# Gate logits of a two-layer mixture-of-experts block as extra columns of its projection and convolution matmuls

## The edit

The layer norm ahead of a gate only subtracts a mean and scales a row, and a scale doesn't move the order of its logits. The gate weights are centred once (a matmul by identity minus 1/128), so the logits of the unnormed rows are a linear function of x. They are built as extra columns: the projection's weights get 16 columns, proj_w times the centred weights, and the back-transposing identity gets 8. The residual's own part comes from gate matmuls on the transposed, normed input of each mixer, times its deviation. Each tile's sum then carries its logits, and the top two are found tile by tile in the attention loop and the convolution loop. The routing loses its norm, transposes, gate matmuls and top two at its head; it starts with the one-hot. Statistics are aggregated beside the rank matmuls, the deviation scales the gap, and ScalarE writes the normed rows, which go to the token table in two halves. The softmax of the two values moves into the expert loop.

```diff
-for _name, _n in (("q_w", C), ("k_w", C), ("v_w", C), ("ds_w", 4 * C), ("proj_w", C), ("pw_w", C), ("wg", E0), ("wr", E1),
+for _name, _n in (("q_w", C), ("k_w", C), ("v_w", C), ("ds_w", 4 * C), ("pw_w", C), ("wg", E0), ("wr", E1),
                   ("dw_w", TAPS), ("q_b", 1), ("k_b", 1), ("ds_b", 1), ("ln_w", 1), ("ln_b", 1), ("dw_b", 1), ("pw_b", 1),
-                  ("bn_g", 2), ("bn_b", 2), ("bn_m", 2), ("bn_v", 2)):
+                  ("bn_g", 2), ("bn_b", 2), ("bn_m", 2), ("bn_v", 2), ("proj_b", 1), ("proj_w", C)):
     COLS[_name] = (_at, _at + _n)
     _at += _n
 NCOL = _at
-
-
-def program(nc, x_tok, cols, rows, w01, wo, w1, w2, b1, b2, out):
+CE = C + E0
...
-        xin = sb("xin", [P, NT, C])
-        col = sb("col", [P, NCOL])
+        xin = sb("xin", [P, NT, CE])
+        col = sb("col", [P, NCOL + 2 * E0])
+        proj_o_sb = sb("proj_o_sb", [P, C])
...
-        ident = sb("ident", [P, P])
+        ident_wr = sb("ident_wr", [P, P + E1])
+        ident = ident_wr[:, 0:P]
+        centre = sb("centre", [P, P])
+        proj_b_all = sb("proj_b_all", [P, P])
+        w_gate = sb("w_gate", [P, E0 + E1])
...
-        kept = qT[:].rearrange("p (s b c) -> p s b c", s=2, b=BATCH)
+        kept1 = qT[:, 0:BATCH * C].rearrange("p (b c) -> p b c", b=BATCH)
+        kept2 = sb("kept2", [P, BATCH, C + E1])
...
             for m in range(2):
-                sp.wait_ge(rows_norm, NT * (m + 1))
-                sp.dma_start(tokens[m].rearrange("(t p) c -> p t c", p=P), xn[:]).then_inc(tokens_out[m], 16)
+                for hf in range(2):
+                    tiles = slice(hf * 4, hf * 4 + 4)
+                    sp.wait_ge(rows_norm, NT * m + 4 * (hf + 1))
+                    sp.dma_start(tokens[m].rearrange("(t p) c -> p t c", p=P)[:, tiles, :], xn[:, tiles, :]).then_inc(tokens_out[m], 16)
...
+            pool.wait_ge(ident_made, 1)
+            nc.gpsimd.tensor_scalar(centre[:], ident[:], -1.0 / C, None, ALU.add).then_inc(centre_made, 1)
...
+            nc.gpsimd.tensor_scalar(proj_b_all[:], ident[:], 0.0, c_("proj_b"), ALU.mult, ALU.add).then_inc(bias_made, 1)
...
-                pool.wait_ge(tokens_out[m], 16)
+                pool.wait_ge(tokens_out[m], 32)
...
+            act.wait_ge(w_gate_mm, 1)
+            nc.scalar.copy(w_gate[:], bank[2][:, 0:E0 + E1]).then_inc(w_gate_done, 1)
+            nc.scalar.copy(ident_wr[:, P:P + E1], bank[2][:, E0:E0 + E1]).then_inc(w_gate_done, 1)
             act.wait_ge(xn_tr, 1)
             nc.scalar.copy(xnT[:, 0:512], bank[0][:]).then_inc(xnT_lo, 1)
+            act.wait_ge(proj_g_mm, 1)
+            nc.scalar.copy(col[:, NCOL:NCOL + 2 * E0], bank[3][:, 0:2 * E0]).then_inc(proj_g_done, 1)
...
                 ln_std(2 + 2 * m)
-                act.wait_ge(rows_tr, 2 * m + 1)
-                nc.scalar.copy(xnT[:, 0:512], bank[0][:]).then_inc(rowsT_lo, 1)
+                act.wait_ge(shift_done, m + 1)
+                for t in range(NT):
+                    nc.scalar.activation(xn[:, t, :], (x1, x3)[m][:, t, 0:C], ACT.Identity, bias=shift[:, t:t + 1], scale=rstd[:, t:t + 1]).then_inc(rows_norm, 1)
                 act.wait_ge(gap_done, m + 1)
                 nc.scalar.activation(egap[:], gap[:], ACT.Exp).then_inc(egap_done, 1)
...
+            for b in range(BATCH):
+                nc.scalar.copy(xnT[:, b * HW:(b + 1) * HW], bank[(0, 1, 6, 7)[b]][:, 0:HW]).then_inc(x2_nat, 1)
...
+            def first_two(t, x, E):
+
+                lg = x[:, t, C:C + E]
+                link(nc.vector.max(top[:, t, :], lg))
+                step(nc.vector.max_index(top_i[:, t, :], top[:, t, :], lg))
...
+                    if i == 3:
+                        xg = xres[:, :, C:CE]
+                        dve.wait_ge(x_gate_mm, 1)
+                        link(nc.vector.tensor_tensor(xg, bank[7][:, 2 * P:2 * P + NT * E0].rearrange("p (t e) -> p t e", e=E0),
+                                                     std[:].unsqueeze(2).broadcast_to([P, NT, E0]), ALU.mult))
+                        dve.wait_ge(proj_g_done, 1)
+                        nc.vector.tensor_tensor(xg, xg, col[:, NCOL + E0:NCOL + 2 * E0].unsqueeze(1).broadcast_to([P, NT, E0]), ALU.add).then_inc(x_gate_done, 1)
...
-                    nc.vector.tensor_tensor(x1[:, t, :], bank[6 + t % 2][:, P:2 * P], xres[:, t, :], ALU.add).then_inc(x1_tile, 1)
+                    if t == 0:
+                        dve.wait_ge(x_gate_done, 1)
+                    nc.vector.tensor_tensor(x1[:, t, :], bank[6 + t % 2][:, P:P + CE], xres[:, t, :], ALU.add).then_inc(x1_tile, 1)
                     if t >= 1:
                         dve.wait_ge(x1_tile, t)
-                        row_stats(t - 1, x1[:, t - 1, :])
-
-            def route(m, src):
+                        row_stats(t - 1, x1[:, t - 1, 0:C])
+                        first_two(t - 1, x1, E0)
+
+            def route(m):
 
                 E, nb = EXP[m], NBLK[m]
-                layernorm(2 + 2 * m, NT, src, tile_row, rows_norm)
-                dve.wait_ge(rows_tr, 2 * m + 2)
-                nc.vector.tensor_copy(xnT[:, 512:1024], bank[1][:]).then_inc(rowsT_hi, 1)
-                dve.wait_ge(logit_mm, m + 1)
-                lg = bank[2][:, 0:NT * E].rearrange("p (t e) -> p t e", e=E)
-                for t in range(NT):
-                    step(nc.vector.max(top[:, t, :], lg[:, t, :]))
-                settle()
-                nc.vector.tensor_tensor(gap[:], top[:, :, 1], top[:, :, 0], ALU.subtract).then_inc(gap_done, 1)
-                for t in range(NT):
-                    step(nc.vector.max_index(top_i[:, t, :], top[:, t, :], lg[:, t, :]))
                 settle()
                 link(nc.vector.tensor_copy(idx_f[:].rearrange("p (t k) -> p t k", k=TOPK), top_i[:, :, 0:TOPK]))
                 dve.wait_ge(tables_made, 1)
@@ -585,17 +615,20 @@
                                         ALU.is_equal).then_inc(onehot_done, 1)
                 dve.wait_ge(onehot_done, m + 1)
 
-                dve.wait_ge(egap_done, m + 1)
-                link(nc.vector.tensor_scalar_add(den[:], egap[:], 1.0))
-                link(nc.vector.reciprocal(gap[:], den[:]))
-                step(nc.vector.tensor_copy(gates[:, :, 0], gap[:]))
-                step(nc.vector.tensor_tensor(gates[:, :, 1], gap[:], egap[:], ALU.mult))
-
+                for t in range(NT):
+                    last = nc.vector.bn_aggr(mv[:, t, :], stats[:, t, :])
+                last.then_inc(var_done, 1)
+                link(nc.vector.tensor_tensor(gap[:], top[:, :, 1], top[:, :, 0], ALU.subtract))
                 dve.wait_ge(rank_mm, m + 1)
                 incl_, pl = incl[:, 0:E, :], place[:, :, 0:E]
...
                 link(nc.vector.tensor_tensor_scan(incl_.rearrange("p e g -> p (e g)"), all_ones[:, 0:NG * E], bank[4][:, 0:NG * E],
                                                   0.0, ALU.mult, ALU.add))
+                dve.wait_ge(std_done, 3 + 2 * m)
+                dve.wait_ge(var_done, 3 + 2 * m)
+                link(nc.vector.reciprocal(rstd[:], std[:]))
+                nc.vector.scalar_tensor_tensor(out=shift[:], in0=mv[:, :, 0], scalar=-1.0, in1=rstd[:], op0=ALU.mult, op1=ALU.mult).then_inc(shift_done, 1)
+                nc.vector.tensor_tensor(gap[:], gap[:], rstd[:], ALU.mult).then_inc(gap_done, 1)
                 link(nc.vector.tensor_tensor(pl, bank[3][:, 0:NG * E].rearrange("p (g e) -> p g e", e=E), incl_.rearrange("p e g -> p g e"), ALU.add))
...
+            def answer_gates(m):
+
+                dve.wait_ge(egap_done, m + 1)
+                link(nc.vector.tensor_scalar_add(den[:], egap[:], 1.0))
+                link(nc.vector.reciprocal(gates[:, :, 0], den[:]))
+                step(nc.vector.tensor_tensor(gates[:, :, 1], gates[:, :, 0], egap[:], ALU.mult))
+                settle()
...
-                nc.vector.scalar_tensor_tensor(out=kept[:, stage, b, :], in0=amax[:, stage, b:b + 1].broadcast_to([P, C]), scalar=threshold,
+                nc.vector.scalar_tensor_tensor(out=(kept1, kept2)[stage][:, b, :], in0=amax[:, stage, b:b + 1].broadcast_to([P, (C, C + E1)[stage]]), scalar=threshold,
...
                 if 0 <= i - 2 < BATCH:
-                    judge(1, i - 2, h2, relu2, PW_THRESH, ident[:], keep2)
+                    judge(1, i - 2, h2, relu2, PW_THRESH, ident_wr[:], keep2)
                 if 0 <= i - 3 < BATCH:
                     b = i - 3
+                    if b == 0:
+                        dve.wait_ge(x2_gate_mm, 1)
+                        nc.vector.tensor_tensor(x2[:, :, C:C + E1], bank[1][:, 320:320 + NT * E1].rearrange("p (t e) -> p t e", e=E1),
+                                                std[:].unsqueeze(2).broadcast_to([P, NT, E1]), ALU.mult).then_inc(x2_gate_done, 1)
+                        dve.wait_ge(x2_gate_done, 1)
                     dve.wait_ge(back_mm, b + 1)
-                    nc.vector.tensor_tensor(x3[:, 2 * b:2 * b + 2, :], bank[b % 2][:, 0:2 * P].rearrange("p (t c) -> p t c", t=2),
```

(108 more changed lines are left out.)

4 lines of the change are left out of this document (2 added, 2 removed).

## The program it belongs to

```python
x = x + L0_conv(ln_c(x))            # attention with 8 heads, keys from a stride-2 convolution, out @ proj_w.T + proj_b
t = to_tokens(x)
t = t + L0_ffn(ln_t(t))             # 16 experts, top 2
x = from_tokens(t)
x = x + L1_conv(ln_c(x))            # depthwise 3x3, batch norm, relu, prune; pointwise, batch norm, relu, prune
t = to_tokens(x)
t = t + L1_ffn(ln_t(t))             # 8 experts, top 2

def L0_ffn(x):
    gate_logits = x @ wg
    top_vals, top_idx = top_k(gate_logits, 2)
    top_w = softmax(top_vals)
    for e in range(16):
        h = silu(x @ w0[e]) * (x @ w1[e])
        out += dense_w[..., e:e + 1] * (h @ wo[e])
def ln_t(v):                        # ln_c is the same over the channels of an image
    return (v - mean(v, -1)) / sqrt(var(v, -1) + eps)
```

## The kernel as it stood

| | |
|---|---|
| time, median of 3 runs | 244.18 us (243.66 to 246.31) |
| the profiled execution: its own time, its span | 245.74 us, 244.0 us |
| busy share of the span: PE, PE loads, DVE, ACT, POOL | 71%, 59%, 54%, 32%, 31% |
| chain that ended last, by engine | PE 57%, DVE 20%, DMA 10%, issue 5%, ACT 3%, POOL 3% |
| starts of the score matmul (L815) in the attention loop, by the chain | 38.01, 40.59, 43.07, 45.54 us |
| VectorE in the attention loop, mean of one: L544, L547, L553, L556, L561, L477 | 690, 691, 203, 291, 282, 281 ns |
| write of the token table, issue to landing | 2.9 us |
| one ScalarE copy of 128x128 out of PSUM (L412) | 265 ns |
| slot table done (L616), by the chain: first and second routing | 72.04, 176.96 us |

### Profiler output for the unedited kernel

One profiled execution on the slowest core, in us unless ns is written; L12 is line 12 of the kernel. 1 busy time (PEld: TensorE's weight loads), 2 busy tenths in 40 slices (PEclk: granted clock), 3 DMA queues, 4 the chain that ended last, 5 costly groups with the idle time before them and its releaser, 6 DMA issues.

```text
span 244.0 us, 4084 instructions
## 1 busy us (share of the span) xinstructions
PE 173.8 (71%) x1140; PEld 145.2 (59%) x1140; DVE 130.9 (54%) x498; ACT 77.0 (32%) x202; POOL 75.7 (31%) x102
## 2 busy tenths in 40 slices
PE   0158769968148899999950499655477999999910
PEld 0143447757024899999840168444226999998910
DVE  2854678854892244545432999975941222321236
ACT  0301644553002344332230022421005565565600
POOL 3790000000007771037673000000067732554610
PEclk9999999996557799999995589955557999999965
DMA  6970000002005877677315100002048664561043
GB/s 202 389 308 0 0 1 3 0 1 86 0 4 180 260 222 224 190 197 244 107 54 147 36 4 0 0 0 86 0 124 271 187 192 145 163 176 34 33 155 125
DMA packets 15844, 27.76 MB, mean 114 GB/s; under 512 B 2376, under 2 KB 7120, under 8 KB 15312
## 3 DMA queue, kind: packets, MB, share of 16 engines
q1 hardware_dynamic: 13776, 23.32, 30.0%
q0 software_dynamic: 2048, 4.20, 5.9%
HBM read 23.83 MB, written 3.67 MB: 113 GB/s over the span
## 4 chain that ended last, share of the span: by engine, by line
PE 57%; DVE 20%; DMA 10%; issue 5%; ACT 3%; POOL 3%; DVEq 0%; SPq 0%; POOLq 0%; ACTq 0%
PE bank L885 21%; PE bank L900 13%; DMA xblk<-tokens,slot_tok 4%; PE bank L815 3%; PE bank L922 3%; PE bank L853 3%; PE bank L833 3%; PE bank L773 2%; DMA ysel<-answers 2%; DVE work L609 2%; DVE xn L488 2%; DMA col<-cols 2%; DMA answers<-ysort,slot_pair 2%; DVE ysel L678 2%; DVE stats L477 2%
## 5 line engine op out<-in xcount | busy, mean ns | idle before, releaser
L343 POOL DMA_INDIRECT xblk<-tokens,slot_tok x32 | 30.6, 956 | 109.9 <-DVE slot_tok L616 100.8
L885 PE MATMUL bank<-xT,wcur 128*128 x432 | 60.6, 286 | 1.0 <-issue 1.0
L885 PEld LDWEIGHTS bank<-xT,wcur 128*128 128x128 f32 x432 | 55.5, 201 | 1.6 <-issue 1.4
L348 POOL DMA_INDIRECT answers<-ysort,slot_pair x32 | 31.0, 969 | 40.0 <-DVE ysort L646 38.4
L452 ACT ACTIVATE hidT<-bank,b_sb 128x128 f32<-128x128 f32 x92 | 26.2, 368 | 18.0 <-PE bank L900 16.6
L666 DVE TENSOR_TENSOR hidT<-act_in,bank 128x256 f32<-128x256 f32 x31 | 13.0, 421 | 29.1 <-PE bank L900 21.1
L646 DVE SCALAR_TENSOR_TENSOR ysort<-bank,mine,ysort 128x128 f32 x54 | 18.8, 347 | 15.4 <-PE bank L900 15.1
L900 PE MATMUL bank<-w_sb,hidT 128*128 x184 | 24.1, 275 | 0.0
L900 PEld LDWEIGHTS bank<-w_sb,hidT 128*128 128x128 f32 x184 | 22.4, 192 | 0.0
L417 ACT ACTIVATE act_in<-bank 128x256 f32<-128x256 f32 x31 | 11.9, 383 | 26.2 <-PE bank L885 26.2
L773 PE MATMUL bank<-ident,xn 128*128 128x128 f32 x24 | 6.7, 443 | 17.9 <-DVE xn L488 17.9
(11 more groups left out here) (176 smaller groups left out, 274.1 us busy)
## 6 DMA issues: line engine op xcount, KB each, us to landing
wcur<-w SPq DMA_DIRECT2D x54, 256.0 KB, 3.2
wo_sb<-wo SPq DMA_DIRECT2D x2, 1024.0 KB, 9.1
w_sb<-w SPq DMA_DIRECT2D x2, 1024.0 KB
ysel<-answers SPq DMA_DIRECT2D x8, 256.0 KB, 3.4
tokens<-xn SPq DMA_DIRECT2D x2, 512.0 KB, 2.9
col<-cols SPq DMA_DIRECT2D x1, 600.0 KB, 4.7
xin<-x_tok SPq DMA_DIRECT2D x1, 512.0 KB, 3.7
xblk<-tokens,slot_tok POOLq DMA_INDIRECT x32, 3.6
```

Of the source, the lines that this page charges most:

```text
L343: pool.indirect_dma_start(xblk[:, j, :], None, tokens[m], bass.IndirectOffsetOnAxis(ap=slot_tok[:, j:j + 1], axis=0)).then_inc(blk_in[m][j ...
L348: pool.indirect_dma_start(answers[m], bass.IndirectOffsetOnAxis(ap=slot_pair[:, j:j + 1], axis=0), ysort[:, j, :], None).then_inc(y_out[m] ...
L885: ins = mm(bank[2 + b % 2][:, c * P:(c + 1) * P], wcur[:, b % WSLOTS, c * P:(c + 1) * P], xT[:, bass.ds(at, 1), :], start=True, stop=True)
```

## Expected

Each routing step was taken as one serial chain on the critical path; first routing -4.6 us, second -3.0 after what comes back, so 244.2 - 7.6 = 236.6 us, range 233.0 to 240.5.

## Timing with the edit

Faster: a run takes 3.9% less time than it did.

The changed kernel took 233.67 us (median of 4 runs, 233.22 to 235.6); the kernel before took 245.25 us in its four (243.66 to 246.88). The ratio is 0.9608, 95% interval 0.9568 to 0.9648: 3.9% faster, or 9.6 us of 244.18. Every ratio here compares fast runs alone, which is why it is not the quotient of the two medians (0.953), and it leaves out, for one, two of the four executions of the kernel with its top two back at the head (245.6 and 245.79 us). The profiled execution took 233.22 us, its span was 231.2 us. The profiled execution before was one of the longer ones (245.74 us), so the two spans differ by 12.8 us, some 3 us more than the times do.

The account below looks back on a forecast made before the run.

Parts of the forecast that it names:

- the serial head of both routings: Statistics to top two, before the one-hot: 9.4 and 9.25 us leave the critical path, 18.65 together.
- Gate matmuls in the loops: Eight in the attention loop, eight ahead of the convolution's pointwise matmul: 1.8 us added on the path in each.
- Top two in the attention loop: VectorE next to no slack, about 0.42 us a tile: 2.4 of 3.4 us counted on the path.
- Top two in the convolution loop: After the pointwise matmul VectorE is the path: 8 x 0.42 = 3.4 us nearly in full, gate product 0.25.
- The rest behind the cast: After the scan: reciprocal, shift and gap add 0.6 us a routing; second routing's aggregation, replacing gate arithmetic, adds 0.2.
- The experts stay as they are: Both expert stages: no change, 0 us.
- A late token table, the strongest way to a slower kernel: Token writes land late, gathers start 3 us later, lower clock lasts longer: near 247 us; slower by over 1%: 0.04.

## Afterwards

### Why the prediction was right, and which of its terms were off

The prediction said 236.6 us, 7.6 us less, in a range from 233.0 to 240.5. The changed kernel took 233.67 us and is 9.6 us faster by the ratio. The way and the mechanism were right; the work that comes back in the loops was put too high, and the time came out only 0.7 us inside the lower end of the range.

**The main cause.** The kernel is 9.6 us faster (ratio 0.9608, 0.9568 to 0.9648) because the serial head of both routings left the path: between the last tile's statistics and the index cast the chain had 9.4 us at the first routing and 9.25 at the second, of aggregation, norm, transposes, gate matmuls and top two, and all that remains there is one tile's top two, 0.4 us. Of these 18.65 us 8.0 came back on the chain: gate matmuls of 1.3 and 1.8 us, top twos and a product of 1.1 and 2.8 us, and 0.5 and 0.6 us behind the casts. That leaves 10.7 us by the chain, where the prediction had 7.6. The times show 1.1 us less than the chain; as each chain is from one execution, that rest is not explained.

Undone one by one, the parts tell where the net gain lies. With the norm alone put back at the head the ratio was 0.9821 (239.38 us), by the ratios 5.2 us above the changed kernel: the larger half of the gain is the norm beside the routing. The other 4.4 us that this kernel gains on the one before are those of the extra columns and the moved top twos. With the top two alone put back the ratio was 0.9626: that move gave nothing measurable, since a batch of 1.9 us was traded for about as much in the loops. So about 4 us go to the extra columns. They took eight transposes and eight gate matmuls (5.5 us by the chain) from each head and cost 3.1 us of gate matmuls in the loops, which would make 7.9 us; it is less, because the transposes had run beside the norms, so that either alone still holds up the head (3.4 less 1.65 us, twice, is 3.5 of the 7.9):

```profile
55.37 2.14 DVE L488 TENSOR_SCALAR xn<-x,mv,rstd 128x128 f32<-128x128 f32 x8
...
55.77 2.27 PE L773 MATMUL bank<-ident,xn 128*128 128x128 f32 x8 [2.40 <-DVE xn L488]
```

Ahead of the transposes the norm had cost 1.65 us a head in the kernel before; put back alone it cost 3.4 us a head. The columns alone, with both norm and top two at the head, were not run.

**Gate matmuls in the loops: right in the convolution, 0.5 us too dear in the attention.** The prediction said 1.8 us in each loop, from the price of narrow passes. The convolution's stretch grew by 1.78 us. The attention loop became 1.3 us shorter when they were left out. They are on TensorE's path in both places.

**Top two in the attention loop: the term that was off most.** The prediction added the mean durations of VectorE's operations (2.44 us of a period of 2.48), found no slack, and put 2.4 us for eight top twos. Without the gate matmuls, but with the top two in the loop, the kernel took 18.12 us from the first score matmul to the maximum of the last tile's scores, against 18.00 before; from there to the cast it took 8.60 us, against 7.66 to the last statistics before. So they cost 1.1 us, nearly all of it behind that maximum. With the top two taken out of the loops the figure is 0.9 us. The gate matmuls cost 1.3 us in place of 1.8, so the stretch came out 1.8 us better than said (-7.0 for -5.2). The error was to add durations: two operations of VectorE in a row overlap. A sum of 282 to 297 ns advances the chain by 0.20 to 0.22 us, a top two of 160 + 92 + 168 ns by 0.36 at the most. In the loop before, VectorE was busy for 14.60 us of 18.00, so 3.4 us were free, of which 0.2 to 0.5 us lay in each iteration in the middle of the loop:

```profile
28.44:46.44 18.00, 15.80 (x92) 10.79 (x93) 14.60 (x41) 8.92 (x18) 0.00 (x0) 1.00 0.00 1
```

(The window, its length, busy time of PE, weight loads, DVE, ACT and POOL, granted clock, DMA.) The Trainium skill, in "Perfetto Trace Analysis", section "Optimizing Scalar/DVE Operations", gives each VectorE operation a fixed data-access overhead and says that a profile shows about twice that overhead, as half of it overlaps with the next instruction; this trace agrees in kind, with 0.20 us of advance for 282 ns shown.

**Top two in the convolution loop: right in mechanism, a quarter too dear.** VectorE is the path there. The stretch from the pointwise matmul to the last statistics took 8.2 us before, and up to the cast it takes 10.95 now: 2.8 us for eight top twos and the gate product, where 3.65 were said. By the chain a top two advances it by 0.34 us and not by the 0.42 that the durations add up to, eight by 2.7 us; the product adds 0.26 us, and a wait of 0.24 us for the back-transposed matmul is gone.

**The rest behind the cast: right in size.** It cost 0.5 and 0.6 us (0.6 and 0.8 said) for reciprocal, shift and gap. The aggregation hid behind the rank matmuls at the first routing. At the second it is on the chain with the gap, 0.71 us, in the place of the gate arithmetic's 0.68.

**"The experts stay as they are": not quite.** By the profiled executions, one of each kernel, the two expert stages are 0.6 and 1.6 us shorter. They hold the same work. In the kernel before, the granted clock at each entry rose to full, fell again to half for about 3.4 us and rose once more; in the changed kernel it rose once. Filler matmuls at the entry of the kernel before took the second fall away and shortened the stages by 0.4 and 1.1 us, but its time stayed (0.9986, 0.9948 to 1.0024). So the clock has a part in the difference of the two spans (12.8 us), and in the measured gain probably no more than 1.3 us. Why the changed kernel is spared the second fall is open. The wait for the gathers alone doesn't tell: in the second stage TensorE was idle for 1.60 us ahead of the fall before and for 1.12 us in the changed kernel, but with the norm put back at the head it was idle for 1.66 us there and the clock stayed at full. With more TensorE work behind the rank matmuls the clock rose 6 us later than in the changed kernel in the first stage and 0.9 us later in the second, which tells no rule.

**A late token table, the strongest way to a slower kernel, stayed away by less than was said.** The prediction let the norms take 2.4 us and the write 2.9, with 1 and 0.7 us to spare before the slot table. ScalarE took 3.18 us for the norms; each half of the table landed in 2.3 us, and the spare time was 0.7 and 0.3 us. The two errors offset each other, which is luck. With two extra matmuls behind the rank matmuls one write took 4.1 us, and the gathers started on it 1.1 us after the slot table. So that wait can come, but it isn't on the chain of the changed kernel.

### What to carry to other kernels

When a chain of small serial steps stands between two stages and a linear map is the reason for it, carry the map's result as extra columns of a matmul that runs anyway, and let the norm that only scales it run beside what follows. The gain is the length of the chain less what comes back elsewhere: here 18.65 us left the heads and 9.6 us were gained. Moving the remaining small operations into the loops is worth it only where the loop's engine has real slack; read that from its busy time in a window of the loop, not from a sum of the mean durations of its operations. Before trusting a saving in a stage ahead of matmuls, look at the granted clock where those start: 3.1 us saved in the loops bought nothing measurable in one run here, with expert stages that were 2 us longer and tokens that went to other experts.

### What the runs showed of the hardware

- Leaving out the gate matmuls, 3.1 us of TensorE work in two loops (ratio 0.9603), was no faster than keeping them (0.9608). The logits then lack a part, and tokens go to other experts in as many units. The expert stages behind the loops were 0.9 and 1.0 us longer, and the granted clock, full once, was near half again (0.60 and 0.54 in two stretches of 2 us). With filler matmuls in the waits for the gathers the same kernel's stages took 53.76 and 51.21 us (53.69 and 50.63 in the changed kernel) and the ratio was 0.9535 (0.9458 to 0.9612); the intervals overlap, so this cause is likely and not shown. The Trainium skill, in "TensorE: Matmul & The Clock Gate", section "HAM oscillation — how this bites in real kernels", describes a kernel whose clock falls again at each wait for a transfer between short runs of matmuls. Here a wait of 0.8 to 1.6 us stood ahead of each second fall, but the changed kernel had waits of 0.7 and 1.1 us and the kernel with the norm put back one of 1.66 us, and their clocks stayed up.
- The clock isn't the same in two executions: with the attention loop unchanged, one profiled execution had 0.57 between 33 and 37 us, where the kernel before had 1.00, and lost 1.5 us to it; it had 0.50 between 23 and 26 us too, where the other had 1.00. The Trainium skill, again in "TensorE: Matmul & The Clock Gate", section "Part 1: The HAM clock gate (the "warmup" mystery)", says that the time which a kernel's start spends at the lower clock varies from run to run; these two traces show a difference of that kind in the middle of a kernel.
- Operations of VectorE that stand in a row overlap in the profile: a sum of 128x128 shown with 282 ns advances the chain by 0.20 to 0.22 us, and a top two of three instructions, shown with 160 + 92 + 168 ns, by 0.34 to 0.36 us.
